# Routed experts behind a graph layer: fixed slot regions per expert, one grouped block from combination to dispatch, and results added to the output by indirect transfers

### What does this kernel compute?

```python
agg = segment_sum(xn[src], dst)
h_neigh = agg / maximum(deg, 1.0)[:, None]
x = x + relu(xn @ W_self + h_neigh @ W_neigh + b) + mix(xn)
...
xn = (x - mu) * rsqrt(var + EPS) * gamma + beta
logits = xn @ Wr + br
top_vals, top_idx = top_k(logits, 2)
w = softmax(top_vals)                       # w_full: its values at the two experts, else 0
for e in range(8):
    h = gelu(xn @ W1[e] + b1[e])            # 256 -> 512
    y = y + (h @ W2[e] + b2[e]) * w_full[..., e, None]
x = x + y
```

### What was edited?

The slot table `stab` gets a fixed region of 25 tiles for each of the eight experts, and its rows grow from 256 to 265 words: the row, the node's number, and its shares for the eight experts. It is filled, in `aggregate`, with blank rows whose node number points to a spare row. `combine1`, `route` and `dispatch` become one block, `spread`, which works on groups of 6, 8, 8 and 3 tiles: the slots of a group need only the counts of the groups before it, and are scattered when they are known. X is stored to a table `otab` in DRAM. `experts` finds its 56 tiles by a computed list, multiplies the results by the shares that came with the rows, and adds them to `otab` by indirect transfers, each behind the one before; at the end one transfer copies `otab` to the output. The loops of these stages are unrolled. `collect` is gone. Some buffers of the earlier stages share memory under new names.

```diff
+SW = D + 1 + NE
...
-    stab = nc.dram_tensor("stab", (ST * P + 2 * (T * P - N), D), fp32, kind="Internal").ap()
-    ytab = nc.dram_tensor("ytab", (ST * P, D), fp32, kind="Internal").ap()
+    stab = nc.dram_tensor("stab", ((NE * TN + 1) * P + 2 * (T * P - N), SW), fp32, kind="Internal").ap()
+    otab = nc.dram_tensor("otab", ((T + 1) * P, D), fp32, kind="Internal").ap()
...
@@ aggregate: sync @@
-                slots = stab[0:ST * P, :].rearrange("(j p r) d -> j p r d", p=P, r=2)
-                for j in range(ST // 2):
-                    sp.dma_start(slots[j], wide_zero[:, :, :]).then_inc(stab_zero, 16)
+                for j in range(NE * TN // FILL):
+                    sp.wait_ge(acc_full, (S - 2 * G) * j // (NE * TN // FILL) + 1)
+                    sp.dma_start(slots[:, FILL * j:FILL * (j + 1), :], blank[:, :].unsqueeze(1).broadcast_to([P, FILL, SW])).then_inc(stab_zero, 16)
...
@@ spread: sync @@
+                for a, b in GROUPS:
+                    sp.wait_ge(x_done, b)
+                    sp.dma_start(o_rows[:, a:b, :], X[:, a:b, :]).then_inc(o_stored, 16)
...
@@ spread: gpsimd @@
+                for g, (a, b) in enumerate(GROUPS):
+                    pool.wait_ge(slot_ready, g + 1)
+                    pool.wait_ge(xs_ready, b)
+                    for t in range(a, b):
+                        for k in range(2):
+                            nc.gpsimd.indirect_dma_start(
+                                out=stab, out_offset=bass.IndirectOffsetOnAxis(ap=K.slot[:, t, k:k + 1].bitcast(u32), axis=0),
+                                in_=xs[:, g % 2, t - a, :], in_offset=None).then_inc(sent[g], 16)
...
@@ spread: vector @@
+                combined(list(range(*GROUPS[0])))
+                normalised(0)
+                for g in range(NG):
+                    if g + 1 < NG:
+                        a, b = GROUPS[g + 1]
+                        cut = min(a + HEAD, b)
+                        combined(list(range(a, cut)))
+                    routed(g)
+                    if g + 1 < NG:
+                        if cut < b:
+                            combined(list(range(cut, b)))
+                        normalised(g + 1)
...
+                def combined(ts):
+                    for t in ts:
+                        dve.wait_ge(g_full, t + 1)
+                        nc.vector.scalar_tensor_tensor(G[:, t, :], psG[t % 3][:, 0:D], rdeg[:, t:t + 1], G[:, t, :], ALU.mult, ALU.add).then_inc(g_ready, 1)
+                    dve.wait_ge(g_ready, ts[-1] + 1)
+                    for t in ts:
+                        nc.vector.scalar_tensor_tensor(X[:, t, :], G[:, t, :], 0.0, X[:, t, :], ALU.max, ALU.add).then_inc(x_done, 1)
...
+                def routed(g):
+                    dve.wait_ge(l_full, b)
+                    after(nc.vector.tensor_tensor(logit[:, 0:n, :], by_tile(psL[:, 0:n * NE]), br[:, :].unsqueeze(1).broadcast_to([P, n, NE]), ALU.add))
+                    first(logit[:, 0:n, :], top, one, n)
...
+                    first(left[:, 0:n, :], top2, two, n)
...
+                    nc.vector.tensor_copy(K.slot[:, a:b, :], slot[:, 0:n, :]).then_inc(slot_ready, 1)
...
@@ spread: tensor @@
+                for g in range(NG):
+                    neighbours(SEGMENTS[3 * g])
+                    neighbours(SEGMENTS[3 * g + 1])
+                    logits(g)
+                    neighbours(SEGMENTS[3 * g + 2])
+                    ranks(g)
...
@@ experts: sync, gpsimd and vector @@
+                    at = tile_values(sp, K.where, i, R, NE * TN)
...
+                        if j >= RX:
+                            sp.wait_ge(added, 16 * (j - RX + 1))
+                        sp.dma_start(rows[:, j % RX, :], tiles[bass.ds(at[h], 1), :, :].rearrange("a p d -> (a p) d")).then_inc(rows_in[j % RX], 16)
+                sp.wait_ge(added, 16 * ST)
+                wide = lambda a: a.rearrange("(a b) d -> a (b d)", b=TN)
+                sp.dma_start(wide(out), wide(otab[0:N, :])).then_inc(stored, 16)
...
+                for j in range(ST):
+                    pool.wait_ge(y_ready, j + 1)
+                    if j > 0:
+                        pool.wait_ge(added, 16 * j)
+                    nc.gpsimd.indirect_dma_start(
+                        out=otab, out_offset=bass.IndirectOffsetOnAxis(ap=rows[:, j % RX, D:D + 1].bitcast(u32), axis=0),
+                        in_=y[:, j % RY, :], in_offset=None, compute_op=ALU.add).then_inc(added, 16)
...
+                        if j >= RY:
+                            dve.wait_ge(added, 16 * (j - RY + 1))
+                        nc.vector.tensor_tensor(y[:, j % RY, :].unsqueeze(1), psO[j % 2][:, 0:D].unsqueeze(1), b2[:, bass.ds(e[h], 1), :], ALU.add).then_inc(y_set, 1)
+                        dve.wait_ge(y_set, j + 1)
+                        share = rows[:, j % RX, D + 1:SW]
+                        nc.vector.tensor_scalar(y[:, j % RY, :], y[:, j % RY, :], share[:, bass.ds(e[h], 1)], None, ALU.mult).then_inc(y_ready, 1)
```

More of the change, by code:

```diff
@@ L88, in _, with aggregate @@
                 pool.tensor_copy(K.iota[:, :], iotai[:, :])
-def aggregate(nc, I, K, ztab, stab):
+def aggregate(nc, I, K, ztab, stab, otab):
     fp32, i32, ALU, ACT = mybir.dt.float32, mybir.dt.int32, mybir.AluOpType, mybir.ActivationFunctionType
@@ L97, in aggregate @@
     GRAM, MIX = T // 2, 2 * T + 8
+    FILL = 5
     with ExitStack() as ctx:
@@ L149, in _ @@
                 nc.vector.memset(K.agg[:, :, :], 0.0).then_inc(agg_zero, 1)
-                nc.vector.memset(wide_zero[:, :, :], 0.0).then_inc(wide_zero_set, 1)
+                nc.vector.memset(blank[:, :], 0.0).then_inc(blank_set, 1)
+                dve.wait_ge(blank_set, 1)
+                nc.vector.tensor_scalar(blank[:, D:D + 1].bitcast(i32), K.rowi[:, :], T * P, None, ALU.add).then_inc(blank_set, 1)
                 def tiles(st):
@@ L320, in _ @@
                         mix((st - MIX) // 3)
[L323 to L404, removed]
@@ L647, in dispatch @@
-def dispatch(nc, K, stab):
-    fp32, i32, ALU = mybir.dt.float32, mybir.dt.int32, mybir.AluOpType
-    R = 5
-    with ExitStack() as ctx:
-        def sem(n):
-            return K.sem(f"di_{n}")
-        xs = ctx.enter_context(nc.sbuf_tensor("di_xs", [P, R, D], fp32))
-        cur = ctx.enter_context(nc.sbuf_tensor("di_cur", [P, R, 2], i32))
-        xs_ready, passed, sent = sem("xs_ready"), sem("passed"), [sem(f"sent{h}") for h in range(R)]
-        with nc.Block() as block:
-            @block.vector
-            def _(dve):
-                def norm(t, h):
-                    nc.vector.tensor_copy(cur[:, h, :].unsqueeze(1), K.slot[:, bass.ds(t, 1), :])
-                    nc.vector.tensor_scalar(xs[:, h, :].unsqueeze(1), K.X[:, bass.ds(t, 1), :], K.mean[:, bass.ds(t, 1)],
-                                            K.rstd[:, bass.ds(t, 1)], ALU.subtract, ALU.mult).then_inc(xs_ready, 1)
-                for h in range(R):
-                    norm(h, h)
-                with dve.Fori(1, TN // R) as i:
-                    for h in range(R):
-                        dve.wait_ge(sent[h], i * (16 * 2))
-                        dve.sem_inc(passed, 1)
-                        norm(R * i + h, h)
-            @block.gpsimd
-            def _(pool):
-                with pool.Fori(0, TN // R) as i:
-                    for h in range(R):
-                        pool.wait_ge(xs_ready, 1)
-                        pool.sem_inc(xs_ready, -1)
-                        for k in range(2):
-                            nc.gpsimd.indirect_dma_start(
-                                out=stab, out_offset=bass.IndirectOffsetOnAxis(ap=cur[:, h, k:k + 1].bitcast(mybir.dt.uint32), axis=0),
-                                in_=xs[:, h, :], in_offset=None).then_inc(sent[h], 16)
-                for h in range(R):
-                    pool.wait_ge(sent[h], TN // R * (16 * 2))
@@ L686, in experts @@
-def experts(nc, I, K, stab, ytab):
-    fp32, ALU, ACT = mybir.dt.float32, mybir.AluOpType, mybir.ActivationFunctionType
+def experts(nc, I, K, stab, otab, out):
+    fp32, u32, ALU, ACT = mybir.dt.float32, mybir.dt.uint32, mybir.AluOpType, mybir.ActivationFunctionType
     M = FF1 // P
-    R = 4
+    R, RY, RX = 4, 4, 8
     with ExitStack() as ctx:
@@ L701, in experts, with tile_values @@
         gamma, beta = sb("gamma", [P, C]), sb("beta", [P, C])
-        rows, xT, pre, act_h = sb("rows", [P, R, D]), sb("xT", [P, 2, C, P]), sb("pre", [P, 2, FF1]), sb("h", [P, 2, FF1])
-        hT, y = sb("hT", [P, 2, FF1]), sb("y", [P, R, D])
+        rows, xT, pre, act_h = sb("rows", [P, RX, SW]), sb("xT", [P, 2, C, P]), sb("pre", [P, 2, FF1]), sb("h", [P, 2, FF1])
+        hT, y = sb("hT", [P, 2, FF1]), sb("y", [P, RY, D])
         psX, psH, psU, psO = ps("psX"), ps("psH"), [ps("psU0"), ps("psU1")], [ps("psO0"), ps("psO1")]
-        rows_in, y_out = [sem(f"rows_in{h}") for h in range(R)], [sem(f"y_out{h}") for h in range(R)]
```

(195 more changed lines are left out.)

565 lines of the change are left out of this document (247 added, 318 removed).

### Where does the old version spend its time?

One profiled execution on the slowest core, in us unless ns is written; L12 is line 12 of the kernel. 1 busy time (PEld: TensorE's weight loads), 2 busy tenths in 40 slices (PEclk: granted clock), 3 DMA queues, 4 the chain that ended last, 5 costly groups with the idle time before them and its releaser, 6 DMA issues. The chain is left out here.

```text
span 1972.8 us, 23696 instructions
## 1 busy us (share of the span) xinstructions
PE 1388.0 (70%) x5740; PEld 1008.9 (51%) x5741; DVE 1121.4 (57%) x3122; ACT 902.7 (46%) x2123; POOL 950.0 (48%) x960
## 2 busy tenths in 40 slices
PE   4997867776777749999466666766657505999940
PEld 3665545554555427888355554544446503666620
DVE  5458978887878889758443333444436421444433
ACT  2558767766777636645344444444432201323310
POOL 2375777777777400000577777777750071000036
PEclk9998887888778869999799888988878557999975
DMA  3643544454445240010833333333322421211224
GB/s 110 157 116 101 148 132 132 131 149 129 130 132 143 60 123 1 0 36 22 309 105 107 104 106 105 106 105 105 106 86 79 161 104 51 64 61 61 63 84 137
DMA packets 108430, 205.18 MB, mean 104 GB/s; under 512 B 25953, under 2 KB 64794, under 8 KB 107938
## 3 DMA queue, kind: packets, MB, share of 16 engines
q0 software_dynamic: 44992, 124.35, 22.5%
q1 hardware_dynamic: 63330, 79.60, 12.5%
HBM read 171.54 MB, written 32.33 MB: 103 GB/s over the span
## 5 line engine op out<-in xcount | busy, mean ns | idle before, releaser
L142 POOL DMA_INDIRECT ag_rows<-ztab,src_s x416 | 393.3, 945 | 407.6 <-POOLq L919 281.2
L1062 POOL DMA_INDIRECT ga_rows<-htab,src_s x416 | 449.1, 1080 | 201.3 <-issue 117.6
L311 PE MATMUL ag_psA<-ag_rows,ag_hot 128*128 128x256 f32 x832 | 252.1, 454 | 189.7 <-ACT ag_hot L233 105.0
L159 DVE TENSOR_TENSOR agg<-agg,ag_psA 128x256 f32 x416 | 175.3, 421 | 295.5 <-PE ag_psA L311 243.4
L311 PEld LDWEIGHTS ag_psA<-ag_rows,ag_hot 128*128 128x128 f32 x832 | 177.4, 223 | 253.9 <-ACT ag_hot L233 124.8
L1773 PE MATMUL ga_bank<-ga_rows,ga_hot 128*128 128x273 f32 x832 | 282.3, 472 | 14.2 <-DVE acc L1279 12.5
L230 ACT ACTIVATE ag_off<-iota,base 128x128 f32<-128x128 f32 x416 | 132.6, 390 | 248.5 <-PE ag_psA L311 239.4
L1773 PEld LDWEIGHTS ga_bank<-ga_rows,ga_hot 128*128 128x128 f32 x832 | 171.8, 227 | 74.3 <-DVE acc L1279 19.7
L1279 DVE TENSOR_TENSOR acc<-acc,ga_bank 128x273 f32 x416 | 177.9, 428 | 34.0 <-PE ga_bank L1773 20.8
L874 POOL DMA_INDIRECT co_y<-ytab,co_cur x50 | 47.9, 957 | 276.8 <-DVE co_cur L882 261.9
L780 ACT ACTIVATE ex_xT<-ex_psX,ex_beta,ex_gamma 128x128 f32<-128x128 f32 x112 | 45.2, 454 | 249.7 <-ACTq L777 249.7
(11 more groups left out here) (443 smaller groups left out, 2357.0 us busy)
## 6 DMA issues: line engine op xcount, KB each, us to landing
ga_rel<-dtab SPq DMA_DIRECT2D x26, 512.0 KB, 4.1
w<-in_f_W SPq DMA_DIRECT2D x2, 4096.0 KB, 20.0
stab<-ag_wide_zero SPq DMA_DIRECT2D x28, 256.0 KB, 4.9
ex_rows<-stab SPq DMA_DIRECT2D x56, 128.0 KB, 2.0
ytab<-ex_y SPq DMA_DIRECT2D x56, 128.0 KB, 1.7
ga_rows<-htab,src_s POOLq DMA_INDIRECT x416
ga_caps<-ctab SPq DMA_DIRECT2D x208, 32.0 KB
ag_rows<-ztab,src_s POOLq DMA_INDIRECT x416, 2.8
```

What stands on the lines that cost most here:

```text
L142: nc.gpsimd.indirect_dma_start(out=rows[:, st % R, k, :], out_offset=None, in_=ztab, in_offset=bass.IndirectOffsetOnAxis(ap=K.src_s[:, st ...
L159: nc.vector.tensor_tensor(K.agg[:, bass.ds(n, 1), :], K.agg[:, bass.ds(n, 1), :], psA[a % G][:, 0:D].unsqueeze(1), ALU.add).then_inc(added, 1)
L311: nc.tensor.matmul(psA[j][:, 0:D], hot[:, st % 2, j, :], rows[:, st % R, j, :], start=True, stop=True).then_inc(acc_full, 1)
L1062: nc.gpsimd.indirect_dma_start(out=rows[:, b % U, k, 0:TW], out_offset=None, in_=htab, in_offset=bass.IndirectOffsetOnAxis(ap=K.src_s[:, b ...
```

### How long did it take before?

| | |
|---|---|
| time, median of 3 runs | 1973.94 us (1973.47 to 1975.25) |
| the profiled execution's own time | 1974.52 us |
| its span in the profile | 1972.8 us |
| granted TensorE clock, mean | 0.845 of full speed |
| busy: TensorE / VectorE / ScalarE / GpSimd | 1388.0 / 1121.4 / 902.7 / 950.0 us |
| expert products on TensorE (L812 and L830) | 108.5 and 107.2 us |
| scatter issues on GpSimd (L679) | 50 of 975 ns |
| gather issues of the collection (L874) | 50 of 957 ns |

### What happened to the run time?

The kernel now needs 3.4% less time.

The kernel takes 1908.85 us, the median of 4 runs (1905.36 to 1910.49), where the kernel before took 1974.6 beside it: a ratio of 0.9663 (95% interval 0.9645 to 0.9680), about 66 us less. The profiled execution took 1909.91 us, its span is 1908.0 us and the mean granted clock 0.851.

A forecast was written before the change was run, and what follows sets the result against it. Four stages waiting for each other after the aggregation, with VectorE bounding combination to dispatch: 1974 - 50 (tail) - 24 (combination to dispatch) + 6 (experts) + 2 (fill) = 1908 us, between 1872 and 1946; faster 0.93.

The forecast's parts named there:

- the experts' term: Experts' loop: TensorE's work stays, but each result's add waits for the one before; 0 to 30 us more, likeliest 6.
- the 150 us from combination to dispatch: Aggregation's end to TensorE's start on the experts: a pipeline over four groups takes 150 us against 173.6, 24 saved.
- The tail: Behind the last expert result: the 77 us collection gives way to a last add and one copy, about 50 us saved.
- The overlap of scatters and routing: Combination to dispatch: most of the 50 scatters, going out at 2.55 us a pair, overlap with VectorE.
- the bound of that block: Combination to dispatch: VectorE becomes the bound, with combination 36 us, norm chains 18, routing chains 40, logit waits 31, start 8.
- The chain of adds: Experts' stage: each result is added by an indirect transfer that waits for the one before; likeliest 6 us more.
- The price of one add: Experts' stage: one add, with its read of the old row, takes 3.5 to 5 us, beside 4.45 for a tile.
- The strongest way to the other side: Experts' stage: at 6 us each, 56 adds take 336 us where the experts took 249; end at about 1987 us.
- The larger fill of the slot table: Filling 27 MB for 7 beside a gather limited by its issue: 2 us more.

### Why was the prediction right?

The forecast was 1908 us, and 1908.85 were measured. Its four terms were 50 us less in the tail, 24 less from combination to dispatch, 6 more for the experts and 2 more for the aggregation; the traces show 48 and 23 less, 3 and 4 more. So the two large gains came where they were forecast. That the sum is off by only 1 us is partly luck: the experts' term is the difference of two larger amounts that nearly cancel, and the 150 us from combination to dispatch was put together otherwise than it ran.

- **The tail was the largest gain, as forecast.** The collection, 50 gathers with VectorE's additions behind the last expert result, was said to give way to one add and one copy, for about 50 us. Measured, the time from the last result to the end fell from 76.1 to 27.9 us, by 48. With the old collection put back behind the new front it is 76.3 again, and the kernel takes 1943.55 us, 32 more by the ratios: less than 48, because the experts' stage is then 15.4 us shorter. What is left in the tail was put together otherwise than forecast: the copy took 11.9 us, not 15 with starts and ends of about 7, and 12 us pass before the last add is issued, because three adds are still to go out one after another when the last result is there.
- **The overlap of scatters and routing carries the front, as forecast.** Combination to dispatch was put at 150 us and took 150.2, after 173.2. With all scatters held back until the last group's slots were known, the same block took 199.9 us and the kernel 1964.13. Some 2.5 us of that belong to a load that this variant moved. So without the overlap the new block is some 24 us longer than the old stages, and the overlap hides some 47. The 24 us lie ahead of the last slots (they were known 123.9 us behind the aggregation, 98.6 before); how much of that is the chains of steps that each group repeats, and how much the work that was added for the shares, was not tried apart.
- **VectorE was not the bound of that block all the way.** The forecast had 94 us of VectorE's steps, 31 of waits for the router's logits and a start of 8, so 133 to the last slots, and 17 behind them. The last slots came after 127.0 us, with VectorE busy for 66.1 us of the whole block and 34.5 of waits for logits: the steps were put too high, and some waits were left out. 23.2 us followed, because GpSimd was the bound there: it was still issuing the third group's scatters for 5.7 us after the last group's slots were known.
- **The chain of adds was the mis-sized term.** It was forecast as 6 us more in the experts' stage, with one add set beside 4.45 us a tile, the whole stage divided by its 56 tiles. TensorE's own step was 4.24 us before and 4.10 after. With the adds in two chains on two tables the kernel took 1884.18 us, 26 less, and from TensorE's start on the experts to the last add it was 241.6 us for 264.2. So the chain costs 22.6 us, half of them ahead of the last result (241.3 us for 252.3) and half in the tail (16.4 us for 27.9). The experts' stage is still only 2.8 us longer than before because of a gain that the prediction did not see: with the results written out plainly it takes 236.9 us for 249.5, 12.6 less. Of the 4.4 us between 236.9 and 241.3, 1.9 lie ahead of the second layer's products of the first tile; the rest is not resolved.
- **The price of one add, 3.5 to 5 us, was right:** it came to 4.57 from issue to issue. An add is issued in 1.56 us and lands 3.8 us after the issue's start; a plain scatter in the same place took 0.97 and 2.4. With plain writes in the unchanged chain the kernel took 1883.17 us, so here the wait for the one before is nearly free when the round trip is shorter than TensorE's 4.10 us for a tile. The Trainium skill, "DMA: Bandwidth & Descriptors", section "Rules for kernel authors", says that an accumulating transfer reads its destination and writes it later and that nothing holds the bytes in between, so that one has to wait for the earlier one's semaphore: that is what this chain is for, since a node's two experts add to the same row. No run here lets two adds meet on a row. By the fit in the section "Anatomy of one DMA — SWDGE (gpsimd) path" of that page of the Trainium skill, 2.0 us and the bytes by 436 GB/s, a transfer of 128 KB is estimated at 2.3 us; the plain scatter's 2.4 agrees, and the add's 3.8 does not.
- **The strongest way to the other side did not come.** It asked for 6 us an add (its end at about 1987 us leaves out the 2 us of the larger fill). At 4.57 us an add against 4.10 a tile the lag grows by half a microsecond a tile, and four result buffers took it up for the first 34 tiles but three: VectorE waited for an add in 24 of 56 tiles, 51.1 us in all. The adds keep their spacing meanwhile, so more buffers would presumably move the last result and not the last add; that was not tried.
- **The larger fill of the slot table** (27 MB for 7) was put at 2 us. The aggregation ended at 1477.6 us, 3.6 later than before, but between 1473.6 and 1479.2 in the four variants that were run, which fill the same table, so this term isn't resolved.

The main cause of the 66 us is thus twofold: the collection gave way to adds and one copy (48 us less behind the last result, 32 less for the kernel once the serial adds are paid), and the scatters are hidden beside the routing (the block 23 us shorter). The 12.6 us of the experts' loop, which were not forecast, make up most of the rest, less the 3.6 us by which the aggregation ended later.

### What carries over to other kernels?

Where a gather behind the last result is replaced by adds that go out with the results, price one add as a round trip, from its issue to the next one's, and set it beside the time of one tile: here a chain of plain writes, shorter than the tile, was nearly free, and the chain of adds, longer than the tile, was the stage's clock. A second chain on a second table gave the difference back, less what it takes to join the two tables, which was not measured. Set the round trip beside the step of the engine that paces the stage, not beside the stage's time divided by its tiles. Splitting a serial block into groups pays by what it hides less what the groups add to the chain (here some 47 us less 24); look also at which engine still has a queue when the last group is ready. A sum that comes out right can hold two errors, so it is worth measuring each term.

### What was not expected of the hardware?

- An indirect add is dearer to issue than an indirect write of the same 128 rows, 1.56 us of GpSimd for 0.97, and it lands 1.4 us later (3.8 for 2.4).
- The copy of 3125 KB between two tables in DRAM took 11.9 us from issue to landing, 269 GB/s. The forecast's 210 GB/s was the mean of a stretch of 55 us in which weights were loaded and the DMA engines were busy for 0.60 of the time.
- The experts' unrolled loop, with eight row buffers for four, ran at 4.10 us a tile on TensorE where the rolled one had 4.24, with the same products; from the first tile to the last that is 8.9 of the 12.6 us by which the stage became shorter where the results are written out plainly.
